# Kernel with Strassen-like layers on eight cores: input sums S6 moved from VectorE to GpSimd, S3 of the first large layer moved to the end of the projection

**Profiler page.** One profiled execution on the slowest core, in us unless ns is written; L12 is line 12 of the kernel. 1 busy time (PEld: TensorE's weight loads), 2 busy tenths in 40 slices (PEclk: granted clock), 3 DMA queues, 4 the chain that ended last, 5 costly groups with the idle time before them and its releaser, 6 DMA issues.

```text
span 4959.2 us, 80517 instructions; the slowest of 8 cores (4939.5 to 4959.2 us)
## 1 busy us (share of the span) xinstructions
PE 4887.8 (99%) x30064; PEld 2745.8 (55%) x30064; DVE 2632.4 (53%) x3301; ACT 961.9 (19%) x1519; POOL 513.1 (10%) x978
## 2 busy tenths in 40 slices
PE   8999999999999999999999999999999999999999
PEld 4556566555555555555555555555555555555555
DVE  3555655655446446455464464554644745546446
ACT  3311111232111111321111113211111133111110
POOL 1011111000111110001111100011111100111110
PEclk9999999999999999999999999999999999999999
DMA  7686666846766668567666585576666855766665
GB/s 129 107 154 115 110 120 120 173 85 125 135 110 103 108 109 174 89 114 142 108 109 107 104 180 89 106 154 103 107 110 107 177 87 106 152 109 101 111 109 121
DMA packets 166055, 592.51 MB, mean 119 GB/s; under 512 B 18096, under 2 KB 18224, under 8 KB 165680
## 3 DMA queue, kind: packets, MB, share of 16 engines
q0 software_dynamic: 138496, 503.39, 60.4%
q1 hardware_dynamic: 27040, 83.90, 5.2%
q10 hardware_dynamic: 144, 0.09, 0.0%
HBM read 1057.05 MB, written 33.55 MB: 220 GB/s over the span
## 4 chain that ended last, share of the span: by engine, by line
PE 93%; DMA 3%; DVE 2%; issue 1%; ACT 0%; DVEq 0%; SPq 0%; POOL 0%; POOLq 0%; ACTq 0%
PE PS L356 66%; PE PS L470 18%; PE PS L387 5%; PE PS L405 2%; DMA raw<-wts 2%; PE PS L487 2%; DMA part<-zJ 1%; DVE wsum L546 0%; DMA zB<-x 0%; PE PS L299 0%; DVE zF L575 0%; PE PS L441 0%; DVE zJ L575 0%; DVE Yb L609 0%; PE PS L422 0%
## 5 line engine op out<-in xcount | busy, mean ns | idle before, releaser
L546 DVE TENSOR_TENSOR wsum<-raw 128x2048 bf16<-128x2048 bf16 x900 | 1094.4, 1218 | 256.8 <-PE PS L356 146.0
L218 POOL DMA_DIRECT2D raw<-wts x958 | 507.1, 529 | 4394.2 <-PE PS L356 1764.4
L470 PE MATMUL PS<-zJ,raw 128*128 128x416 bf16 (+1 forms) x5120 | 894.7, 336 | 7.5 <-issue 7.2
L609 DVE TENSOR_TENSOR Xb<-PS,Xb 128x416 f32<-128x416 f32 (+1 forms) x540 | 315.4, 584 | 871.3 <-PE PS L356 870.7
L470 PEld LDWEIGHTS PS<-zJ,raw 128*128 128x128 bf16 x5120 | 497.1, 98 | 391.6 <-issue 11.5
L356 PE MATMUL PS<-zA,wsum 128*128 128x416 bf16 (+1 forms) x2880 | 528.1, 336 | 5.0 <-DVE Yb L609 2.8
L356 PE MATMUL PS<-zE,wsum 128*128 128x416 bf16 (+1 forms) x2560 | 469.4, 336 | 3.3 <-DVE wsum L546 2.2
L356 PE MATMUL PS<-zB,wsum 128*128 128x416 bf16 (+1 forms) x2560 | 469.4, 336 | 1.0 <-ACT zJ L964 1.0
L356 PEld LDWEIGHTS PS<-zA,wsum 128*128 128x128 bf16 x2880 | 280.7, 98 | 223.0 <-issue 8.7
L609 DVE TENSOR_TENSOR Yb<-PS,Yb 128x416 f32<-128x416 f32 (+1 forms) x360 | 210.2, 584 | 306.8 <-PE PS L356 306.7
L356 PEld LDWEIGHTS PS<-zE,wsum 128*128 128x128 bf16 x2560 | 250.0, 98 | 197.8 <-issue 6.0
(11 more groups left out here) (109 smaller groups left out, 3912.1 us busy)
## 6 DMA issues: line engine op xcount, KB each, us to landing
raw<-wts POOLq DMA_DIRECT2D x960, 512.0 KB, 6.3
zK<-x SPq DMA_DIRECT2D x24, 512.0 KB, 10.4
zK<-xf SPq DMA_DIRECT2D x8, 832.0 KB, 7.0
zJ<-xf SPq DMA_DIRECT2D x8, 832.0 KB, 13.9
part<-zK SPq DMA_DIRECT2D x16, 416.0 KB, 14.4
part<-zJ SPq DMA_DIRECT2D x16, 416.0 KB, 20.0
zB<-part SPq DMA_DIRECT2D x8, 832.0 KB, 7.1
zE<-part SPq DMA_DIRECT2D x8, 832.0 KB, 9.8
```

The costliest lines, as they stand in the source:

```text
L218: g.dma_start(out=raw[:, slot_of(u), :], in_=wts[u, :, :]).then_inc(wl[slot_of(u)], 16)
L470: mm = pe.matmul(out=PS[:, 2 * w + h, 0:Th], lhsT=raw[:, slot_of(u), k * 256 + hi * P:k * 256 + (hi + 1) * P], rhs=xn[:, k, h * Th:(h + 1) ...
L546: v.tensor_tensor(out=wsum[:, i, :], in0=a, in1=b, op=op).then_inc(d_ws, 1)
L609: v.tensor_tensor(out=op[0], in0=op[1], in1=op[2], op=op[3]).then_inc(d_cb, 1)
```

**Starting point.**

- time, median of 3 runs (lowest, highest): 5641.03 us (4964.46, 5832.82)
- time of the profiled execution: 4961.05 us
- span of its slowest core (of its fastest): 4959.2 us (4939.5)
- granted TensorE clock, mean of each core: 0.999 to 1.000
- PE busy: 4887.8 us, 99%
- DVE busy: 2632.4 us, 53%
- ACT busy: 961.9 us, 19%
- POOL busy: 513.1 us, 10%, nearly all of it the issue of transfers
- HBM read, written: 1057.05 MB, 33.55 MB: 220 GB/s over the span

**Task.**

```python
xn = layernorm(x)                                   # 1024 features
q, k, v = split(xn @ Wqkv.T)                        # 16 heads of 64
attn = softmax(mask + scale * q @ k.T) @ v
ffn = silu(xn @ w1.T * w1_s) * (xn @ w2.T * w2_s)   # 1024 -> 4096
ffn = gelu(ffn @ h1.T * h1_s)                       # 4096 -> 4096
ffn = gelu(ffn @ h2.T * h2_s)                       # 4096 -> 4096
ffn = ffn @ w3.T * w3_s                             # 4096 -> 1024
out = x + attn @ Wproj.T + ffn
```

**Modification.** S6 of all three layers is made on GpSimd, by `sum6`, after the issue of the layer's fourth weight unit and ahead of the fifth; GpSimd waits there for the layer's input and, in h2 and w3, for the third product of the last pair of the layer before, which reads the buffer that S6 is written to. A new semaphore `g_s6` tells TensorE and VectorE of it. In h1, S3 is made in one go at the end of the projection and no longer during the w1/w2 stage. In h2 and w3, VectorE loses its four S6 sums at the layer's start, and S3 stays where it was.

```diff
@@ -38,12 +38,10 @@
 BATCH = ((0, 5), (5, 10), (10, 15), (15, 16))
 
 ORDER = (
-    (("S1", 0), ("S6", 0), ("S3", 0), ("S1", 1), ("S6", 1), ("S3", 1), ("S7", 0), ("S4", 0), ("S7", 1),
-     ("S4", 1), ("S1", 2), ("S6", 2), ("S3", 2), ("S7", 2), ("S4", 2), ("S1", 3), ("S7", 3), ("S4", 3),
-     ("S6", 3), ("S3", 3)),
+    (("S1", 0), ("S1", 1), ("S7", 0), ("S4", 0), ("S7", 1), ("S4", 1), ("S1", 2), ("S7", 2), ("S4", 2),
+     ("S1", 3), ("S7", 3), ("S4", 3), ("S3", 0), ("S3", 1), ("S3", 2), ("S3", 3)),
     (("S1", 0), ("S1", 1), ("S1", 2), ("S7", 0), ("S7", 1), ("S7", 2), ("S4", 0), ("S4", 1), ("S4", 2),
-     ("S1", 3), ("S7", 3), ("S4", 3), ("S6", 0), ("S6", 1), ("S6", 2), ("S6", 3), ("S3", 0), ("S3", 1),
-     ("S3", 2), ("S3", 3)),
+     ("S1", 3), ("S7", 3), ("S4", 3), ("S3", 0), ("S3", 1), ("S3", 2), ("S3", 3)),
 )
 SUMNO = [{x: i + 1 for i, x in enumerate(ORDER[min(L, 1)])} for L in range(3)]
 
@@ -204,6 +203,19 @@
                         g.wait_ge(d_ws, 5 * q + 4)
                         g.wait_ge(p_m, 7 * q + 5)
 
+            def sum6(t, L, i):
+
+                lo, hi = BATCH[i]
+                Th = TOKS[t] // 2
+                if L == 0:
+                    g.wait_ge(d_h0, 64 * t + 4 * hi)
+                else:
+                    g.wait_ge(a_g, 128 * t + 4 * (PBASE[L] - 16 + hi))
+
+                    g.wait_ge(p_m, 7 * (pair(t, L, 0) - 1) + 3)
+                b11, b12 = (zb[IN[L][x]][:, lo:hi, 0:Th] for x in ("B11", "S3"))
+                g.tensor_tensor(out=zb[IN[L]["S6"]][:, lo:hi, 0:Th], in0=b11, in1=b12, op=ALU.add).then_inc(g_s6, 1)
+
             for t in range(NT):
                 for u in range(NU):
                     if t == 0 and u < 2:
@@ -216,6 +228,10 @@
                     elif t:
                         slot_free(t - 1, u - NRAW + NU)
                     g.dma_start(out=raw[:, slot_of(u), :], in_=wts[u, :, :]).then_inc(wl[slot_of(u)], 16)
+                    for L in range(3):
+                        if u == U_L[L] + 3:
+                            for i in range(4):
+                                sum6(t, L, i)
 
 
         @block.sync
@@ -351,8 +367,10 @@
                                 pe.wait_ge(a_g, 128 * t + 4 * (PBASE[L] - 1 + (k == 15)))
                         else:
                             for i, (lo, _) in enumerate(BATCH):
-                                if k == lo:
-                                    pe.wait_ge(d_bs, 60 * t + 20 * L + SUMNO[L][name, i])
+                                if k == lo and name == "S6":
+                                    pe.wait_ge(g_s6, 12 * t + 4 * L + i + 1)
+                                elif k == lo:
+                                    pe.wait_ge(d_bs, 48 * t + 16 * L + SUMNO[L][name, i])
                     mm = pe.matmul(out=PS[:, BANK[m], 0:Th], lhsT=wt[:, k * P:(k + 1) * P],
                                    rhs=z[:, k, 0:Th], start=(m not in (3, 4, 5) and k == 0),
                                    stop=(k == 15), skip_group_check=True)
@@ -569,9 +587,9 @@
 
                     v.wait_ge(p_m, 7 * (q0 - 1) + {"S1": 1, "S7": 2, "S6": 3, "S4": 1, "S3": 1}[name])
                 if name == "S4":
-                    v.wait_ge(d_bs, 60 * t + 20 * L + SUMNO[L]["S7", i])
+                    v.wait_ge(d_bs, 48 * t + 16 * L + SUMNO[L]["S7", i])
                 if name == "S3":
-                    v.wait_ge(d_bs, 60 * t + 20 * L + SUMNO[L]["S6", i])
+                    v.wait_ge(g_s6, 12 * t + 4 * L + i + 1)
                 v.tensor_tensor(out=zb[IN[L][name]][:, lo:hi, 0:Th], in0=a, in1=b, op=op).then_inc(d_bs, 1)
 
             def combine(t, L, g, i):
@@ -734,16 +752,8 @@
                         soft(g, "norm")
                     if i == 11:
                         input_sum(t, 0, "S1", 0)
-                    elif i == 12:
-                        input_sum(t, 0, "S6", 0)
-                    elif i == 13:
-                        input_sum(t, 0, "S3", 0)
                     elif i == 21:
                         input_sum(t, 0, "S1", 1)
-                    elif i == 22:
-                        input_sum(t, 0, "S6", 1)
-                    elif i == 23:
-                        input_sum(t, 0, "S3", 1)
                     elif i == 24:
                         input_sum(t, 0, "S7", 0)
                     elif i == 25:
@@ -754,9 +764,6 @@
                         input_sum(t, 0, "S4", 1)
                     elif i == 30:
                         input_sum(t, 0, "S1", 2)
-                    elif i == 31:
-                        input_sum(t, 0, "S6", 2)
-                        input_sum(t, 0, "S3", 2)
 
                 for n in range(16):
                     oc, h = divmod(n, 2)
@@ -773,11 +780,10 @@
                         input_sum(t, 0, "S1", 3)
                         input_sum(t, 0, "S7", 3)
                         input_sum(t, 0, "S4", 3)
-                    elif n == 2:
-                        input_sum(t, 0, "S6", 3)
-                        input_sum(t, 0, "S3", 3)
                     elif n in (5, 7, 9, 11, 13):
                         weight_sum(t, 0, 0, (n - 5) // 2)
+                for b in range(4):
+                    input_sum(t, 0, "S3", b)
 
                 def norm(t, g, i):
 
```

More of the change, by code:

```diff
@@ L134, in build_nc @@
         ou = [sem("ou%d" % i) for i in range(8)]
+        g_s6 = sem("g_s6")
         p_m, d_ws, d_cb, a_cp, a_g, d_bs, d_o = (
@@ L801, in _ @@
                         ln = t + 1 < NT and L == 2
[L802 to L805, removed]
+                        if more and not begins:
                             weight_sum(t, nL, ngr, 0)
```

**Outcome.** The edit cost 3.5% of the run time.

The changed kernel takes 5133.77 us (median of 4 runs, 5132.42 to 5135.41). Against runs of the kernel before it is 1.0346 times as long, 95% interval 1.0331 to 1.036, some 172 us.

A forecast was written before the change was run, and what follows sets the result against it. It took TensorE to be bound by weight transfers and the VectorE sums behind them, at the starts of h2 and w3 alone. 4961 + 60 us for held units = 5021, less some 6 us in h1, gave 5015 us, range 4960 to 5100.

The forecast's parts named there:

- Little to win: Whole kernel: TensorE is busy for 4887.8 of 4959.2 us, so at most some 70 us can be won.
- the four sums taken from VectorE in h2 and w3 are worth nothing: Starts of h2 and w3: about 4 us of VectorE sums removed per layer, no gain, as the first combines await products.
- GpSimd's sums would come in time: From 1863.51 three large sums have 6.9 us each before S3 waits; at about twice VectorE's time, S6 is in time.
- Held weight units would cost 60 us: Layer starts: second pair's four units leave late and meet the third pair's, 10 x 6 = 60 us.
- the ten equal terms: Backlog of weight transfers growing by 4 to 8 us at each of ten layer starts, counted as 6 us each.
- Nothing lost in h1: In h1: no loss was counted, only some 6 us won by its lighter VectorE queue, a guess.
- What it adds is on GpSimd's queue: Ends of layers: GpSimd waits for S6's buffer and the last gelu before issuing the second pair's four units, 60 us in all.
- both engines slow each other's sums: Side case: GpSimd and VectorE slow each other's sums, 5100 us or more; no chance of its own given.

**Why the prediction was right or wrong.**

The main cause: GpSimd's S6 sums, which read SBUF, hold up VectorE's sums with both inputs in SBUF that run at the same time. One of 1.23 us took 12.3 to 13.2 us behind four GpSimd sums in each projection, and others took 4.9 to 5.2 us at the ends of h1 and h2. Behind them in VectorE's queue stand the combines and the projection's additions, so TensorE stood for 10.3 us in each of five projections and 7.7 us at each of ten layer starts, 128.3 us together, and its matmuls took 38.8 us longer, 35.9 of them in the products that run at a lower clock behind these stalls: 167 of the 172 us. With memsets in place of GpSimd's sums, which write the same buffer and hold the weights at least as long but read nothing, no input sum of VectorE took more than 1.243 us, and the kernel was 81 us slower than before in place of 172. Taking the reading away does not win back all of the 167 us, as the held weight units cost time of their own once the stalls are gone.

- Little to win, as TensorE was busy for 4887.8 of 4959.2 us, and the four sums taken from VectorE in h2 and w3 are worth nothing, since its next combines wait for products: nothing in the runs speaks against it, and none tests it alone. No kernel was faster, and with S6 moved in h2 and w3 alone it took 1.0226 times as long.
- GpSimd's sums would come in time, at up to 6.9 us each: right. They took 4.10 us undisturbed, 3.3 times VectorE's 1.23 us where about twice was cited, and up to 5.11 us, and neither S3 nor the sixth product (the one that reads S6) waited for them.
- Held weight units would cost 60 us, six at each of ten layer starts, by transfers that meet those of the next pair: the mechanism exists and the sum was near, but the ten equal terms were not. With the hold alone, and no sum on GpSimd, the kernel took 1.0146 times as long, some 73 us. On one core 52.7 us of waits fell in w3's second pair, some 10.5 us in each of five tiles, and at h2's five starts none was over 1.22 us. Nor was it what the change cost. With the same sums and the units of h2 and w3 sent almost at their old moments the kernel took 5124.01 us (one run), 10 us less than the changed one. That the stalls gave the transfers time is the likely reason; no run shows it alone.
- Nothing lost in h1, where a gain of some 6 us was set down as a guess: wrong. With S6 moved and S3 made later in h1 alone the kernel took some 5016 us, 1.0107 times as long, 53 us. The projection has VectorE sums of S7 and S4 next to GpSimd's S6, and results to be taken from PSUM behind them.
- The step that failed was "What it adds is on GpSimd's queue": the sum left out what GpSimd's reading does to the VectorE instructions beside it. That both engines slow each other's sums was named, as a side case of "5100 us or more", without working it out. In the runs VectorE's sums took up to 13.2 us for 1.23, and TensorE stood for 128.3 us behind them. That the sums would meet could have been read from the trace before. In the last pair of a layer VectorE has nine large input sums and four weight sums, all with two SBUF inputs, between combines that TensorE needs within microseconds; three GpSimd sums had to fall among them. How long each would wait for the other, no row before shows.
- The clock was left out altogether. It added some 2.4 us to each of the 15 stalls.

So the forecast of 5015 us had the direction right, but for a hold that cost little beside what it missed: the collision, which set the size.

**What to carry to other kernels.**

Before work that reads SBUF goes to an idle GpSimd, list what VectorE runs in the same microseconds, count each instruction with two SBUF inputs as lasting, at worst, until GpSimd's run of sums has ended, and then ask what stands behind it in VectorE's queue. 4 us of VectorE work saved at a layer's start is worth less than one 1.2 us sum that stretches to 13 us ahead of an addition that frees a PSUM bank. Two costs of one change need not add: a hold worth 73 us alone was worth some 10 us beside the stalls (one run).

**What the runs showed of the hardware.**

- A GpSimd sum of two 5 x 416 bf16 operands took 4.10 us (1.23 us on VectorE), a copy 1.92 us in the projection, a memset 1.83 us.
- In the projection VectorE's sum waited for all four of GpSimd's (13.21 us), with copies in their place for three of four, while at the ends of h1 and h2 the two engines took turns: VectorE's 4.88 and 5.15 us each span one GpSimd sum. There GpSimd's sums were the longer for it, 4.11 us for the first and 5.09 and 5.11 us for the next two. What decides between the two patterns no run here tested.
- After 7.8 us without a matmul TensorE started again at the lower clock: a product of 16 matmuls took 4.93 us at 4722.60 where others took 2.98.
